# A running sum over tokens moved from VectorE to GpSimd in the first phase of a two-layer decoder kernel

## The chip, the cores and the metric

The kernel runs on one core of a Trainium2 chip. The metric is the device time of one execution in microseconds. Five engines take part, each with its own instruction stream: PE (TensorE) multiplies, DVE (VectorE), ACT (ScalarE) and POOL (GpSimd) work on rows in on-chip memory, SP (SyncE) issues transfers. They wait for one another only through semaphores written out by hand.

## The reference, cut to what matters

The whole computation is a decoder of two layers on x of 8 x 256 tokens of width 128, with attention, cross attention and an expert layer in each. The change lies in the first sublayer, a sliding-window attention with a memory that is trained for one step inside the kernel:

```
out_swa = sliding_window_attention([mem, x])
pred    = silu(k @ w1.T + b1) @ w2.T + b2          # k = [mem, x], 2560 rows
grads   = grad(0.5 * sum((pred - out_swa)**2))     # for w1, b1, w2, b2
w1, b1, w2, b2 = (1 - alpha) * old - theta * grads
out_mem = silu(k @ w1.T + b1) @ w2.T + b2          # with the updated weights
```

With z = k @ w1.T + b1 and dz the gradient with respect to z (rows are tokens, 512 columns), the gradient of b1 is the sum of dz over all tokens. That sum is what the change concerns.

## The kernel before, in words

Batches are taken two at a time, so there are four steps of 512 tokens, and a step is cut into four chunks of 128 tokens (c0 to c3). The first step has a fifth chunk, c4, of 64 rows, for the memory. The first phase, `swa_and_gradients(i)`, exists once for each engine, is written out for step 0 and looped over for steps 1 to 3; nothing of the later phases starts before the weights are updated, some 250 us into the run.

In a step, attention comes first, then the prediction and its error, then a loop over the chunks, in which the order is this:

- PE transposes z of a chunk and multiplies for its dh (`z_and_dh`, lines 1010 and 1011). It does this for c0, c1 and c2 ahead, and for c3 (c4) behind the gradients of c0 (c1).
- ACT makes th (tanh, line 1497) and ht (silu, line 1498). From c2 on it waits until PE has done the gradients of the chunk two before, because th and ht have two buffers.
- DVE makes sl in two instructions (lines 1773 and 1774), dz in a third (line 1775) and adds dz to the running sum `dz_sum` in a fourth (line 1777). The first two read two operands from SBUF; the third reads sl from SBUF and dh from a PSUM bank; the fourth reads two operands from SBUF.
- PE waits for dz and does the gradients of the chunk: lines 1021 (dz as weights, x moving), 1022 and 1023. They are called G0 to G4 below.

After the last chunk DVE adds three results of PE to running sums in lines 1779 to 1781 and signals `grads_added`, for which PE waits ahead of its second group of attention scores in the next step. Right behind its last gradients PE does the projections of the next step (lines 897, 898, 901), which ACT and DVE copy before the scores (line 918). After the fourth step PE sums `dz_sum` over its 128 rows (line 1033) for the update of b1.

POOL builds constants at the start. Its next work, `split_k(0)`, the splitting of keys into three bf16 parts (lines 811 to 813), waits for the keys of the second phase, which follow the update.

Of the kernel before, what the change touches and what calls it, by code (L numbers as in the profile page):

```python
# [16 lines left out]
ALU = mybir.AluOpType  # L17
# [3 lines left out]
P = 128  # L21
B, S, D = 8, 256, 128
NB = 2
STEPS = B // NB
T = NB * S
NC = T // P
QC = S // P
M = 64
# [48 lines left out]
def is_first(step):  # L77

    return isinstance(step, int) and step == 0


def wait_apart(eng, passed, sem, value):


    eng.wait_ge(sem, value)
    eng.sem_inc(passed.sem, 1)
# [30 lines left out]
def decoder_kernel(nc, a, out, parts_dram):  # L117
    with ExitStack() as ctx:
        def sb(name, shape, dt=F32, scope=ctx):
            return scope.enter_context(nc.sbuf_tensor(name, shape, dt))  # L120

        def signal(name, per=1, primed=0, extra=0):
            return Signal(ctx.enter_context(nc.semaphore(name)), per, primed, extra)
# [55 lines left out]
        passed = signal("passed")  # L179
# [3 lines left out]
        sums_zero = signal("sums_zero")  # L183
# [34 lines left out]
        sg_ready = signal("sg_ready", NC, extra=1)  # L218
        dz_ready = signal("dz_ready", NC, extra=1)
        grads_ready = signal("grads_ready", NC, extra=1)  # L220
        grads_added = signal("grads_added", 1)
        dve_a = signal("dve_a", 2 * NU + 2 * NC, extra=2 + 1 + 2)
        upd_pe = signal("upd_pe")
# [67 lines left out]
        o_T_ready = signal("o_T_ready")  # L291
        wo_ready = signal("wo_ready")
        x_plus = signal("x_plus")
        x_summed = signal("x_summed")
        var_m = signal("var_m", NB)
        rstd_m = signal("rstd_m", 2 * NB)
        x_norm_m = signal("x_norm_m", NC)
# [112 lines left out]
        dz_sum = sb("dz_sum", [P, HID], scope=scope_a)  # L410
# [12 lines left out]
        dz = sb("dz", [P, 2, HID], scope=stage)  # L423
# [126 lines left out]
        def chunks(i):  # L550

            return NC + (1 if is_first(i) else 0)

        def s_banks(u):
            return (bank[5], bank[6]) if u % 2 == 0 else (bank[0], bank[2])
# [3 lines left out]
        def zd_banks(c):  # L559
            return (bank[5], bank[4])[c % 2], (bank[6], bank[2], bank[7])[c % 3]  # L560
# [55 lines left out]
        def _(sp):  # L616
# [48 lines left out]
            def stack_k(i):  # L665
                sp.wait_ge(*k_saved.at(i))
                for s in range(2):
                    for r, (_, part) in enumerate(TERMS):
                        lo = (2 * r + s) * DH1
                        sp.dma_start(k_stack[lo:lo + DH1, :, s, :], of_heads(0, part)[DH1 * s:DH1 * (s + 1)]).then_inc(k_stacked.sem, 16)  # L670
# [85 lines left out]
        def _(pool):  # L756
# [42 lines left out]
            made.link(pool.tensor_copy(ident_b[:], ident[:]))  # L799
            made.close()  # L800

            def residual(i):

                pool.wait_ge(*x_norm_h.at(i))
                pool.tensor_tensor(x_res[:], X1, x_bo_rows[:].unsqueeze(1).to_broadcast([P, NC, P]), ALU.add).then_inc(x_plus.sem, 1)
# [16 lines left out]
            def mix(i, following):  # L822
                if following:
                    split_k(i + 1)
                    wait_apart(pool, passed, *sT_ready.at(i))
                    masks(i + 1)
                pool.wait_ge(*x_norm_m.at(i))
                pool.tensor_tensor(vT_all[:, bass.ds(i * T, T)], Xm[:].rearrange("p c d -> p (c d)"), Xm[:].rearrange("p c d -> p (c d)"), ALU.add).then_inc(x_twice.sem, 1)
                if following:
                    residual(i + 1)  # L830
                wait_apart(pool, passed, *slots_ready.at(i))
                for n in range(PAIRS):
                    pool.indirect_dma_start(expert_in, bass.IndirectOffsetOnAxis(slot_i[:, n:n + 1], 0), Xm[:, n % NC, :], None).then_inc(scattered.sem, 16)  # L833
# [52 lines left out]
        def _(pe):  # L886
# [142 lines left out]
                swa_and_gradients(i + 1)  # L1029

            pe.wait_ge(*grads_added.before(STEPS))
            for k in range(FC):
                pe.matmul(bank[5][:, k:k + 1], dz_sum[:, k * P:(k + 1) * P], ones[:, 0:1], start=True, stop=True)
            for k in range(FC):
# [667 lines left out]
        def _(dve):  # L1702
# [11 lines left out]
            def swa_and_gradients(i):  # L1714
                nu = chunks(i)
                chain = Chain(dve, dve_a, i)
                dve.wait_ge(*qk_ready.at(i))
                for h in range(2):
                    r = slice(DH0 * h, DH0 * h + DH0)
                    dve.tensor_copy(kpad[r, h, :, M:KW], bank[6][r].rearrange("p (b t) -> p b t", b=NB)).then_inc(k_copied.sem, 1)  # L1720

                def maxima(u):
                    b, c = units[u]
                    n, keys, s = (M, M, u % 2) if c is None else (P, KB, u % 2)
                    if u >= 2:
                        dve.wait_ge(*pT_a.at(i, u - 1))
                    wait_apart(dve, passed, *scores_a.at(i, u + 1))
                    mask = mem_mask if c is None else window
                    for h in range(H0):
                        src = s_banks(u)[h // 2][0:n, (h % 2) * KB:(h % 2) * KB + keys]  # L1730
                        last = dve.tensor_tensor_reduce(probs[0:n, s, h, 0:keys], src, mask[0:n, 0:keys], 1.0, NEG,
                                                        ALU.add, ALU.max, stats[0:n, s, h:h + 1])
                    chain.link(last)
                    dve.tensor_scalar(stats[0:n, s, 4:8], stats[0:n, s, 0:4], -float(DH0) ** -0.5, None, ALU.mult).then_inc(max_a.sem, 1)  # L1734

                def normalise(u):
                    n, keys, s = (M, M, u % 2) if units[u][1] is None else (P, KB, u % 2)
                    dve.wait_ge(*exp_a.at(i, u + 1))
                    chain.link(dve.reciprocal(stats[0:n, s, 12:16], stats[0:n, s, 8:12]))
                    dve.tensor_tensor(probs[0:n, s, :, 0:keys], probs[0:n, s, :, 0:keys],  # L1740
                                      stats[0:n, s, 12:16].unsqueeze(2).to_broadcast([n, H0, keys]), ALU.mult).then_inc(norm_a.sem, 1)

                maxima(0)
                maxima(1)
                normalise(0)
                for u, (b, c) in enumerate(units[:nu]):
                    s = u % 2
                    dve.wait_ge(*pT_a.at(i, u + 1))
                    if c is None:
                        dve.memset(probsT_b[:, s, 0:1], 0.0).then_inc(pTb_copied.sem, 1)  # L1750
                    else:
                        dve.tensor_copy(probsT_b[:, s], bank[4][0:WIN]).then_inc(pTb_copied.sem, 1)
                    if u + 2 < nu:
                        maxima(u + 2)
                    if u + 1 < nu:
                        normalise(u + 1)
                dve.wait_ge(*swa_ready.at(i, 1))
                dve.tensor_copy(vT_all[:, bass.ds(i * T, T)], bank[0][:]).then_inc(vT_copied.sem, 1)

                dve.wait_ge(*vT_copied.at(i))  # L1760
                dve.wait_ge(*pred_a.at(i))
                last = dve.scalar_tensor_tensor(eT[:, 0:T], bank[3][:], b2[:, 0:1], vT_all[:, bass.ds(i * T, T)], ALU.add, ALU.subtract)
                if is_first(i):
                    chain.link(dve.scalar_tensor_tensor(eT[:, T:T + M], bank[4][:, 0:M], b2[:, 0:1], vT_mem[:], ALU.add, ALU.subtract))
                    last = dve.tensor_scalar(eT[:, T:T + M], eT[:, T:T + M], float(B), None, ALU.mult)
                last.then_inc(e_ready.sem, 1)
                for c in range(chunks(i)):
                    n, s = (P if c < NC else M), c % 2
                    dve.wait_ge(*sg_ready.at(i, c + 1))
                    if c >= 2:  # L1770
                        dve.wait_ge(*grads_ready.at(i, c - 1))

                    chain.link(dve.scalar_tensor_tensor(sl[0:n, s], ht[0:n, s], -1.0, th[0:n, s], ALU.add, ALU.mult))
                    chain.link(dve.tensor_tensor(sl[0:n, s], ht[0:n, s], sl[0:n, s], ALU.subtract))
                    dve.scalar_tensor_tensor(dz[0:n, s], sl[0:n, s], 1.0, zd_banks(c)[1][0:n], ALU.add, ALU.mult).then_inc(dz_ready.sem, 1)
                    dve.wait_ge(*dz_ready.at(i, c + 1))
                    dve.tensor_tensor(dz_sum[0:n], dz_sum[0:n], dz[0:n, s], ALU.add)
                dve.wait_ge(*grads_ready.at(i))
                dve.tensor_tensor(grad_b[:], grad_b[:], bank[1][:, 0:1], ALU.add)
                dve.tensor_tensor(grad1[:], grad1[:], bank[0][:], ALU.add)  # L1780
                dve.tensor_tensor(grad2[:], grad2[:], bank[3][:], ALU.add).then_inc(grads_added.sem, 1)
                chain.close()
# [459 lines left out]
```

## Time and profile before

| | |
|---|---|
| times of three runs | 990.33, 993.28, 1000.54 us (median 993.28) |
| the profiled execution's own time | 990.89 us |
| its span | 989.2 us |
| busy in the span: PE, DVE, ACT, POOL | 725.4 (73%), 535.5 (54%), 384.3 (39%), 161.8 us (16%) |
| chain that ended last, by engine | PE 52%, DVE 25%, ACT 8%, issue 7% |
| POOL in the first 11 of 40 slices (24.7 us each), busy tenths | 93000000002 |
| PE's granted clock in the same slices, tenths | 98979989986 |

A busy share is an average over all phases. The first phase is the first ten slices; in it POOL has work in the first two alone. A granted clock of 1.00 is 2.4 GHz and 0.50 is 1.2 GHz. In the views by instruction a square bracket holds the time for which the engine stood idle before that instruction and what ended the idling.

### The profile page before, as it was taken

The page shows a single profiled execution, that of the slowest core. Times are in us where ns is not written, and L with a number is a line of the kernel's source. Part 1 is how long each engine was busy: PE and PEld are TensorE (multiplying, and loading weights), DVE is VectorE, ACT ScalarE, POOL GpSimd, SP SyncE. Part 2 cuts the span into 40 slices and gives each one's busy share as a digit, 9 for nine tenths or more (in the row PEclk, how much of TensorE's full clock was granted, in tenths as well). Part 3 has the DMA queues.
Part 4 walks back from the last instruction along what each step waited for, and adds up shares of the span by engine and source line. Part 5 has one row for each costly group of instructions (what it writes and reads, how often), then busy time and mean ns, then how long its engine had stood idle before and what let it go on. Part 6 is the DMA issues. An engine that isn't in the chain of part 4 may idle for free.

```text
span 989.2 us, 13689 instructions
## 1 busy us (share of the span) xinstructions
PE 725.4 (73%) x4459; PEld 466.5 (47%) x4459; DVE 535.5 (54%) x1947; ACT 384.3 (39%) x892; POOL 161.8 (16%) x206
## 2 busy tenths in 40 slices
PE   5788696877739968977977944999257668666765
PEld 3445353443214654653654733888135436344442
DVE  3445264554337936936938630111245885877865
ACT  3624445263114633533541532323024354353533
POOL 9300000000201014014013013000421411311010
PEclk9897998998668988998995976999688789788887
DMA  7600000100221072063051001321110200200000
GB/s 213 189 11 11 1 22 0 28 26 0 59 52 55 7 90 65 0 86 74 0 70 32 2 6 56 84 57 50 40 43 1 54 11 2 54 12 12 0 12 11
DMA packets 49242, 39.47 MB, mean 40 GB/s; under 512 B 11233, under 2 KB 42657, under 8 KB 49186
## 3 DMA queue, kind: packets, MB, share of 16 engines
q1 hardware_dynamic: 47138, 34.62, 15.7%
q0 software_dynamic: 2048, 4.20, 1.6%
q8 instruction: 24, 0.39, 0.2%
q14 instruction: 32, 0.26, 0.1%
HBM read 27.20 MB, written 11.60 MB: 39 GB/s over the span
## 4 chain that ended last, share of the span: by engine, by line
PE 52%; DVE 25%; ACT 8%; issue 7%; DMA 4%; SPq 2%; POOL 1%; DVEq 0%; ACTq 0%; POOLq 0%
PE bank L1243 4%; PE bank L1232 4%; PE bank L1345 4%; DVE R L2177 4%; DMA q_stack<-parts_dram 3%; PE bank L1126 2%; PE bank L1129 2%; PE bank L1128 2%; PE bank L1139 2%; PE bank L986 2%; PE bank L918 2%; PE bank L1046 2%; PE bank L1098 2%; DVE bank L1895 2%; PE bank L1053 2%
## 5 line engine op out<-in xcount | busy, mean ns | idle before, releaser
L1895 DVE CUSTOM_DVE_ANT_0 bank<-bank,add_q 128x256 f32<-128x256 f32 x256 | 100.2, 456 | 30.3 <-PE bank L1098 18.0
L1558 ACT ACTIVATE pT<-bank 128x512 f32<-128x512 f32 x128 | 76.1, 597 | 72.9 <-PE bank L1129 70.6
L1345 PE MATMUL bank<-XT,kpad 128*128 128x256 f32 (+1 forms) x256 | 60.7, 368 | 16.1 <-DVE cT L2119 16.1
L1098 PE MATMUL bank<-k_stack,q_stack 96*128 96x256 bf16 x256 | 52.4, 303 | 26.9 <-DMA q_stack<-parts_dram 20.1
L1126 PE MATMUL bank<-q_stack,k_stack 96*128 96x256 bf16 x256 | 70.5, 275 | 1.9 <-DVE mx L1895 1.9
L1128 PE MATMUL bank<-add_k,ident_b 128*128 128x256 bf16 x256 | 70.8, 277 | 0.0
L1129 PE MATMUL bank<-neg_max,head_sel 96*128 96x256 bf16 x256 | 70.6, 276 | 0.0
L1345 PEld LDWEIGHTS bank<-XT,kpad 128*128 128x128 f32 x256 | 49.7, 216 | 26.4 <-DVE cT L2119 18.1
L2119 DVE TENSOR_TENSOR cT<-bank,decay 128x384 f32<-128x384 f32 x64 | 35.1, 554 | 48.3 <-POOL decay L868 28.9
L1583 ACT ACTIVATE he<-bank 128x324 f32<-128x324 f32 x64 | 28.2, 440 | 69.7 <-PE bank L1232 64.2
L868 POOL TENSOR_SCALAR_AFFINE_SELECT decay<-decay 128x256 f32<-128x256 f32 x64 | 26.8, 419 | 159.9 <-ACT decay L1652 159.9
L1098 PEld LDWEIGHTS bank<-k_stack,q_stack 96*128 96x128 bf16 x256 | 25.4, 106 | 52.5 <-DMA q_stack<-parts_dram 18.3
L854 POOL DMA_INDIRECT pair_rows<-expert_out,spot_i x32 | 31.3, 977 | 106.9 <-DMA expert_out<-rows_y 93.5
L1988 DVE COPY rows_y<-bank 108x384 f32<-108x384 f32 x16 | 8.9, 557 | 67.1 <-PE bank L1243 67.1
L811 POOL TENSOR_TENSOR qr<-g,k_parts 128x512 f32<-128x512 f32 x4 | 5.1, 1273 | 239.2 <-ACT k_parts L1529 239.1
L1243 PEld LDWEIGHTS bank<-moe_w,he 128*108 128x108 f32 x384 | 42.8, 173 | 1.3
L1243 PE MATMUL bank<-moe_w,he 128*108 128x128 f32 x384 | 43.1, 273 | 0.0
L1232 PE MATMUL bank<-rowsT,moe_w 128*128 128x324 f32 x128 | 39.2, 462 | 3.3 <-DVE rowsT L1980 3.3
L1449 ACT ACTIVATE probs<-probs,stats 128x192 f32<-128x192 f32 (+1 forms) x68 | 29.6, 436 | 19.2 <-DVE stats L1734 19.2
L833 POOL DMA_INDIRECT expert_in<-Xm,slot_i x32 | 31.3, 977 | 34.9 <-DVE slot_i L1966 26.4
L1409 PE MATMUL bank<-ffn_w,XT 128*128 128x512 f32 x64 | 36.2, 649 | 0.3
L1895 DVE DVE_READ_ACCUMULATOR2_ANT mx<- 128x1 f32 x256 | 35.5, 139 | 0.2
(408 smaller groups left out, 1643.7 us busy)
## 6 DMA issues: line engine op xcount, KB each, us to landing
k_stack<-parts_dram SPq DMA_DIRECT2D x48, 64.0 KB
q_stack<-parts_dram SPq DMA_DIRECT2D x24, 128.0 KB, 7.8
expert_in<-no_rows SPq DMA_DIRECT2D x8, 324.0 KB, 4.1
rows<-expert_in SPq DMA_DIRECT2D x8, 324.0 KB
expert_out<-rows_y SPq DMA_DIRECT2D x8, 324.0 KB
moe_w<-in_L_ffn_w_dram SPq DMA_DIRECT2D x1, 2048.0 KB
parts_dram<-k_parts SPq DMA_DIRECT2D x4, 384.0 KB, 2.5
parts_dram<-q_parts SPq DMA_DIRECT2D x12, 128.0 KB, 1.7
```

The source lines that it names most:

```text
L1098: last = pe.matmul(q_bank(n)[:, c * S:(c + 1) * S], q_stack[:, h // 2, b * S + c * P:b * S + (c + 1) * P], k_stack[:, h // 2, h % 2, b * S ...
L1126: pe.matmul(dst, k_stack[:, h // 2, h % 2, b * S + c * P:b * S + (c + 1) * P], q_stack[:, h // 2, b * S:(b + 1) * S], start=True, stop=False)
L1128: pe.matmul(dst, ident_b[:], add_k[:, b * QC + c, :], start=False, stop=False)
L1129: last = pe.matmul(dst, head_sel[:, h % 8, :], neg_max[:, (n // 8) % 2, :], start=False, stop=True)
L1232: pe.matmul(bank[4 + n % 4][:, 0:HALF], moe_w1[:, e, k * P:(k + 1) * P], rowsT[:, e % 2, half * HALF:(half + 1) * HALF], start=True, stop= ...
L1243: last = pe.matmul(bank[2 + part][0:ROWS, t * P:(t + 1) * P], he[:, e % 2, k, col:col + ROWS], moe_w2[:, e, k, :], start=(k == 0), stop=(k ...
L1345: last = pe.matmul(c_bank(n)[:, lo:lo + width], kpad2[:, h, b * S + c * P:b * S + (c + 1) * P], XT[:, par, q0:q0 + width], start=True, sto ...
L1409: pe.matmul(bank[4 + n % 4][:], XT[:, par, c * P:(c + 1) * P], ffn_w[:, half * 512:(half + 1) * 512], start=True, stop=False)
L1558: act.activation(pT[:, g % 2, j], k_bank(n)[:].rearrange("p (c q) -> p c q", c=QC), ACT.Exp).then_inc(exp_ready.sem, 1)
L1895: last = dve.tensor_tensor_reduce(sc, sc, add_q[:, b * QC + c, :], 1.0, 2.0 * NEG, ALU.add, ALU.max, mx[:, c, h:h + 1])
L2119: dve.tensor_tensor(cT[:, g, j, :], c_bank(n)[:, 0:S + P], decay[:, n % DEEP, :], ALU.mult).then_inc(c_ready.sem, 1)
L2177: ins = dve.scalar_tensor_tensor(R[:, c, :], gl_act[:, (n + u) % 4, j * P:(j + 1) * P], fgate[:, c // QC, e:e + 1], X[:, par, c, :] if e = ...
```

## The change

The fourth DVE instruction of each chunk is taken out, and POOL does the same addition on the same tiles. POOL waits for dz, and for its own last addition; DVE waits for POOL's addition before it overwrites a buffer of dz (two chunks later), and before it adds up the gradients of the step; PE waits for it before it sums `dz_sum`. POOL's additions stand ahead of `split_k(0)` in its stream. A signal that nothing used, `x_summed`, goes.

```diff
+        dz_added = signal("dz_added", NC, extra=1)
...
-        x_summed = signal("x_summed")
...
         @block.gpsimd
...
+            def sum_dz(i):
+                for c in range(chunks(i)):
+                    n, s = (P if c < NC else M), c % 2
+                    wait_apart(pool, passed, *dz_ready.at(i, c + 1))
+                    if c > 0:
+                        pool.wait_ge(*dz_added.at(i, c))
+                    elif not is_first(i):
+                        pool.wait_ge(*dz_added.before(i))
+                    pool.tensor_tensor(dz_sum[0:n], dz_sum[0:n], dz[0:n, s], ALU.add).then_inc(dz_added.sem, 1)
+
+            pool.wait_ge(*sums_zero.at(0))
+            sum_dz(0)
+            with pool.Fori(0, STEPS - 1) as i:
+                sum_dz(i + 1)
...
         @block.tensor
...
             pe.wait_ge(*grads_added.before(STEPS))
+            pe.wait_ge(*dz_added.before(STEPS))
...
         @block.vector
...
                     if c >= 2:
                         dve.wait_ge(*grads_ready.at(i, c - 1))
+                        dve.wait_ge(*dz_added.at(i, c - 1))
...
-                    dve.wait_ge(*dz_ready.at(i, c + 1))
-                    dve.tensor_tensor(dz_sum[0:n], dz_sum[0:n], dz[0:n, s], ALU.add)
                 dve.wait_ge(*grads_ready.at(i))
+                dve.wait_ge(*dz_added.at(i))
                 dve.tensor_tensor(grad_b[:], grad_b[:], bank[1][:, 0:1], ALU.add)
```

## Rows read from the trace of the kernel before

**Rows 1.** DVE's costliest groups from 60 to 251 us: busy, mean ns | idle.
```profile
L1777 DVE TENSOR_TENSOR dz_sum<-dz_sum,dz 128x512 f32<-128x512 f32 (+1 forms) x17 | 11.7, 691 | 0.6
```

**Rows 2.** Chain that ended last, second step: start us, us, what.
```profile
128.93 1.10 PE bank L1021 x2
...
132.41 0.86 PE bank L1021 x2
...
134.96 0.60 ACT ht L1498
```

**Rows 3.** Instructions in order of time, DVE, second step: start us, us.
```profile
128.82 0.69 DVE L1777 TENSOR_TENSOR dz_sum<-dz_sum,dz 128x512 f32<-128x512 f32 x1
...
130.87 0.69 DVE L1775 SCALAR_TENSOR_TENSOR dz<-sl,bank 128x512 f32<-128x512 f32 x1
...
132.34 0.69 DVE L1773 SCALAR_TENSOR_TENSOR sl<-ht,th 128x512 f32<-128x512 f32 x1
...
135.58 0.69 DVE L1773 SCALAR_TENSOR_TENSOR sl<-ht,th 128x512 f32<-128x512 f32 x1 [0.37 <-ACT ht L1498]
...
140.02 0.15 DVE L1779 TENSOR_TENSOR grad_b<-grad_b,bank 128x1 f32<-128x1 f32 x1 [1.57 <-PE bank L1023]
```

**Rows 4.** The same view, ACT and PE (PEld is its weight load).
```profile
131.72 0.59 ACT L1498 ACTIVATE ht<-bank 128x512 f32<-128x512 f32 x1
131.81 0.19 PEld L1021 LDWEIGHTS bank<-dz,xtok 128*128 128x128 f32 x1 [0.24 <-DVE dz L1775]
...
134.54 1.12 PE L1021 MATMUL bank<-dz,xtok 128*128 128x512 f32 x2 [0.19 <-DVE dz L1775]
...
137.78 1.12 PE L1021 MATMUL bank<-dz,xtok 128*128 128x512 f32 x2 [1.03 <-DVE dz L1775]
```

**Rows 5.** The same view, first step.
```profile
70.99 0.69 DVE L1773 SCALAR_TENSOR_TENSOR sl<-ht,th 128x512 f32<-128x512 f32 x1 [0.37 <-ACT ht L1498]
...
74.56 0.68 DVE L1773 SCALAR_TENSOR_TENSOR sl<-ht,th 64x512 f32<-64x512 f32 x1 [0.70 <-ACT ht L1498]
...
76.72 1.12 PE L1021 MATMUL bank<-dz,xtok 64*128 64x512 f32 x2 [1.33 <-DVE dz L1775]
```

**Rows 6.** The same view, after the update, where POOL and DVE overlap.
```profile
254.05 1.21 DVE L1811 TENSOR_TENSOR fb_row<-ffn_b,fb_parts 1x1024 f32<-1x1024 f32 x1
254.61 0.62 ACT L1529 CAST k_parts<-g 128x512 bf16<-128x512 f32 x1
...
255.29 0.68 DVE L1812 CAST fb_m<-fb_row 1x1024 bf16<-1x1024 f32 x1
255.38 1.61 POOL L811 TENSOR_TENSOR qr<-g,k_parts 128x512 f32<-128x512 f32 x1 [221.97 <-ACT k_parts L1529]
256.01 1.26 DVE L1813 COPY fb_parts<-fb_m 1x1024 bf16<-1x1024 bf16 x1
...
257.16 0.61 POOL L812 CAST k_parts<-qr 128x512 bf16<-128x512 f32 x1 [0.17 <-POOL qr L811]
257.28 1.56 DVE L1814 TENSOR_TENSOR fb_parts<-fb_row,fb_m 1x1024 bf16<-1x1024 f32 x1
...
257.85 2.01 POOL L813 TENSOR_TENSOR k_parts<-qr,k_parts 128x512 bf16<-128x512 f32 x1
```

**Rows 7.** The same view, POOL alone, a step later.
```profile
301.94 1.16 POOL L811 TENSOR_TENSOR qr<-g,k_parts 128x512 f32<-128x512 f32 x1 [17.16 <-ACT k_parts L1529]
```

**Rows 8.** Busy time by stretch: us, PE, PEld, DVE, ACT, POOL, granted clock.
```profile
80.00:82.00 2.00, 2.00 (x4) 0.94 (x3) 1.70 (x8) 0.00 (x0) 0.00 (x0) 0.50 0.44 131
```

**Rows 9.** Chain that ended last, from projections to prediction, second and third step.
```profile
78.99 2.00 PE bank L897 x2
...
115.14 5.41 PE bank L986 x8
...
139.98 0.86 PE bank L897 x2
...
171.27 5.21 PE bank L986 x8
```

## The prediction

> **What bounds the kernel now.** I read the groups of instructions by line first, for the size of what is moved: 17 additions of 691 ns, 11.7 us of DVE's time [rows 1]. That is 1.2% of the profiled execution and the most that leaving them out can give. Then I read the chain that ended last through one chunk loop, that of the second step [rows 2]. The reader is to see which lines stand in it: DVE's three instructions of c0, PE's G0 at 128.93, the z of c3, G1 at 132.41, ACT's th and ht of c3, DVE's three of c3, and G3, which begins at 137.78 [rows 4]. Line 1777 isn't there. The instructions in order of time say why, addition by addition, and the third and fourth steps repeat the pattern:
>
> - Behind c0, the sum holds DVE from 128.82 [rows 3], so dz of c1 comes at 131.56 (130.87 + 0.69). But G1 stands behind G0 and the z of c3 in PE's stream, its weights load at 131.81 and its multiplication begins at about 132.4 [rows 2, 4]. PE has no use for an earlier dz.
> - Behind c1, the sum ends as c2 starts at 132.34; but ht of c2 ends at 132.31 (131.72 + 0.59) [rows 3, 4]. ACT was waiting for G0, whose buffers it needs. Without the sum c2 starts at the same time.
> - Behind c2, DVE stands idle for 0.37 us until ht of c3, which hangs on G1 [rows 3].
> - Behind c3, DVE waits 1.57 us for G3 in any case [rows 3].
>
> In the first step the same holds, with idle times of 0.37 us before c3 and 0.70 us before c4 [rows 5]. So DVE is loaded here, yet no addition lies on the path.
>
> **The change, part by part.**
>
> (a) The additions leave DVE: 17 x 0.691 us of busy time, 0 us of path. The cover is named above: PE's queue for c1, ACT for c2, c3 and c4, PE for the last. The bound on the other side is -11.7 us, if all of it were path.
>
> (b) POOL's addition. No row of before has it; the nearest is line 811, two f32 operands of 128x512 from SBUF, one f32 result, 1.16 us undisturbed [rows 7]. From its releaser's end (254.61 + 0.62 = 255.23) to its start at 255.38 pass 0.15 us [rows 6], and I take that for the hop. POOL has no other work here (the slices of the page show none until after the update). Four additions a step fit easily, as dz come at least 2 us apart. The last one would follow the dz for which G3 waits (137.78 [rows 4]), from about 137.9 to 139.0, and DVE's line 1779 starts at 140.02 for PE's sake [rows 3], so the new wait before line 1779 is covered by about 1 us. The wait before c2 and c3 is for an addition already done. Cost by itself: 0.
>
> (c) The waits: one more on DVE from c2 on and one before line 1779, one on PE once. All of them are already met when reached. SP and its transfers aren't touched, and `split_k(0)` behind POOL's loop waits for keys that come 5 us after the last addition. Cost 0.
>
> (d) Taking turns between DVE and POOL. This is where I find a price. Right after the update the two overlap once [rows 6]. POOL's line 811 starts at 255.38 while DVE's cast (line 1812) runs until 255.97; it takes 1.61 us in place of 1.16, until 256.99, or 1.02 us from the cast's end. DVE's copy (line 1813) starts at 256.01 and ends at 257.27, 0.28 us after line 811. Line 1814, with two SBUF operands like line 1811 (1.21 us), takes 1.56 and ends 1.07 us after POOL's line 812. POOL's line 813 takes 2.01 us, and ends 1.02 us after line 1814. Each waits for the other's end, and a waiting engine is served at the next end. The Trainium skill says it as a rule (SBUF — State Buffer, "SBUF: two separate sides"): the port pair that the two engines share is an exclusive lock, for a DVE instruction with two SBUF inputs too. The rows of this overlap agree; line 1775, with one operand in PSUM, is outside that rule, and no row here has POOL beside such an instruction of this shape.
>
> So I go through the second step again with turns of 1.16 us from POOL's free start, 1.02 us from a handover, and 0.55 us for a 0.69 us DVE instruction that had to wait (line 1814 needed 0.14 us less than line 1811 after its wait).
> - c1's line 1773 starts first, at about 128.7 in the sum's place, and ends at 129.40; POOL's first addition gets 129.40 to 130.42; line 1774 ends at 130.97, dz of c1 at 131.69. That is in time for the load at 131.81: G1 doesn't move.
> - POOL's second runs 131.84 to 133.00. c2's line 1773 wants 132.34, ends at 133.55 instead of 133.03; dz of c2 comes at 135.00 instead of 134.49, and G2 starts 0.5 us late (134.54 before); PE had 1.03 us to spare between G2 and G3 [rows 4].
> - POOL's third runs 135.15 to 136.31. c3's line 1773 wants 135.58, ends at 136.86 instead of 136.27. G3, which waits for dz of c3, is 0.59 us late, and with it the next step.
> In the first step c3 loses the same 0.59 us, but c4 starts from ACT, at 74.56, with POOL's fourth addition running 73.88 to 75.04: line 1773 ends 0.34 us late, and so does G4 [rows 5].
>
> The sum: 3 x 0.59 + 0.34 = +2.1 us. Bounds: 0, if the two don't disturb each other, and +5.8 us, if an addition took the 1.61 us of the disturbed line 811 each time (c3 1.49 us late in three steps, c4 1.3). I take +2.1, from the undisturbed row, since its tiles are the same size and type.
>
> One rule speaks against the change as such: the Trainium skill (Perfetto Trace Analysis, "Optimizing Scalar/DVE Operations") says that moving work between these two engines might not help, because of that port. By the rule alone, DVE would lose 1.02 and gain 0.69 us for each addition, 17 x 0.33 = +5.6 us; by the rows most of these turns fall into DVE's idle time or into PE's queue.
>
> **Sum against the times.** The profiled execution took 990.89 us, 1.7 more than its span; with +2.1 it would be 993.0. The runs shown have a median of 993.28 and spread from 990.33 to 1000.54. I take the middle of all four times, 992.1, as the level, and predict **994.2 us**.
>
> **The rivals.**
>
> 1. No turns: the additions are simply hidden. For it: line 1777 isn't on the path. Against it: [rows 6]. Time 992.1.
> 2. DVE's time is path after all, because something in the loop that I take for ACT or PE follows DVE. For it: c2 starts within 0.03 us of both. Against it: the idle times of DVE before c3 and c4. At most -11.7: 980.4, faster than before.
> 3. PE's clock falls more often. At 78.99, behind G4, before which PE had idled 1.33 us [rows 5], the granted clock went to 0.50, 1.2 GHz [rows 8]. From these projections to the prediction the second step took 36.15 us (78.99 to 115.14), the third 31.29 (139.98 to 171.27) [rows 9]. That is 4.9 us a step. With (d) PE idles about 0.5 us more before G2 and 0.1 more before G3. Where the clock falls in one more step, the time is 992.1 + 2.1 + 4.9 = 999.1; in two, 1004.0, slower by over 1%. It decides from the point where a G's wait brings PE as low as before 78.99. Against it: PE idled 1.03 us before G3 in the second step, and the projections behind it ran at full speed (line 897 at 0.86 us in place of 2.00 [rows 9]).
> 4. The same the other way: G4's idle time gets shorter (G3 now ends 0.6 us later, G4 starts 0.34 later), and the clock holds. 992.1 + 2.1 - 4.9 = 989.3.
> 5. POOL becomes the bound: an addition over some 2.2 us makes line 1779 late. Only the disturbed 2.01 us of line 813 comes near; then DVE's copies of the next projections wait. I fold it into rival 3's side, at under 3 us.
>
> **How the numbers follow.** Forecast (d) 0.50; rival 1 0.20; rival 2 0.05; rivals 3 and 5 0.15, half of it over 1%; rival 4 0.10. A measurement of this kernel can tell about 1% from no change, 9.9 us; most of the chance lies inside. Faster by over 1%: rival 2, 0.05. Slower by over 1%: half of rival 3 and some hundredths for a bigger hold in (d), 0.10. Same: 0.85. The range: down to 988, rival 4 with the lower level of the runs; up to 1001, one fall of the clock plus the upper end of (d) at nearly the same chance. Left out are rival 2 and two falls.
>
> **What would show it.** Right: line 1777 gone, POOL's 17 additions of 1.0 to 1.7 us; c2's and c3's line 1773 at 1.2 to 1.3 us where they were 0.69; G3 about 0.6 us later after ht of c3 in each step; line 1779 still released by PE. Wrong: these lines still at 0.69 us (rival 1); c3 earlier than its ht allowed before (rival 2); line 897 in the third or fourth step at 2 us (rival 3) or in the second at 1 us (rival 4); line 1779 released by POOL (rival 5).

## The result and the profile after

The changed kernel took 1000.22 us (median of 4 runs, 997.08 to 1003.78), the kernel before 991.81 us (4 runs); the ratio is 1.0085, 95% interval 1.0048 to 1.0121. That is inside the forecast range and on the forecast side, but 6.0 us above the 994.2 us forecast, and the difference is four times the +2.1 us of the sum. The profiled executions took 997.08 and 990.89 us, spans 995.2 and 989.2. Busy times by the page: DVE 535.3 us (535.5 before), though 17 instructions of 0.69 us are gone, POOL 184.7 (161.8).

First the costliest DVE groups of the changed kernel from 60 to 255 us (busy, mean ns | idle before), beside [rows 1]; line 1777 is gone, and lines 1773, 1774 and 1775 are now 1790, 1791 and 1792:

```profile
L1790 DVE SCALAR_TENSOR_TENSOR sl<-ht,th 128x512 f32<-128x512 f32 x16 | 16.8, 1051 | 21.4 <-ACT ht L1514 21.4
L1791 DVE TENSOR_TENSOR sl<-ht,sl 128x512 f32<-128x512 f32 x16 | 15.8, 988 | 0.6
...
L1792 DVE SCALAR_TENSOR_TENSOR dz<-sl,bank 128x512 f32<-128x512 f32 x16 | 11.0, 687 | 0.5
```

The two instructions with two SBUF operands went from 0.69 to 1.05 and 0.99 us on average; the one with a PSUM operand stayed. No run here puts POOL's addition beside that last one, so whether it would be held isn't shown. In the second step of the changed kernel, in order of time (start us, us, engine, line), the engines are seen taking turns; these rows answer to [rows 3, 4]:

```profile
125.71 0.69 DVE L1790 SCALAR_TENSOR_TENSOR sl<-ht,th 128x512 f32<-128x512 f32 x1 [5.17 <-ACT ht L1514]
...
127.77 0.68 DVE L1790 SCALAR_TENSOR_TENSOR sl<-ht,th 128x512 f32<-128x512 f32 x1
...
128.11 1.46 POOL L810 TENSOR_TENSOR dz_sum<-dz_sum,dz 128x512 f32<-128x512 f32 x1 [49.54 <-DVE dz L1792]
128.49 1.64 DVE L1791 TENSOR_TENSOR sl<-ht,sl 128x512 f32<-128x512 f32 x1
...
130.90 0.19 PEld L1036 LDWEIGHTS bank<-dz,xtok 128*128 128x128 f32 x1 [0.26 <-DVE dz L1792]
131.03 1.26 POOL L810 TENSOR_TENSOR dz_sum<-dz_sum,dz 128x512 f32<-128x512 f32 x1 [1.45 <-DVE dz L1792]
...
131.41 1.43 DVE L1790 SCALAR_TENSOR_TENSOR sl<-ht,th 128x512 f32<-128x512 f32 x1 [0.56 <-ACT ht L1514]
...
133.60 0.69 DVE L1792 SCALAR_TENSOR_TENSOR dz<-sl,bank 128x512 f32<-128x512 f32 x1
...
134.46 1.27 POOL L810 TENSOR_TENSOR dz_sum<-dz_sum,dz 128x512 f32<-128x512 f32 x1 [2.17 <-DVE dz L1792]
134.65 1.63 DVE L1790 SCALAR_TENSOR_TENSOR sl<-ht,th 128x512 f32<-128x512 f32 x1 [0.36 <-ACT ht L1514]
...
137.78 1.13 PE L1036 MATMUL bank<-dz,xtok 128*128 128x512 f32 x2 [1.23 <-DVE dz L1792]
137.91 1.27 POOL L810 TENSOR_TENSOR dz_sum<-dz_sum,dz 128x512 f32<-128x512 f32 x1 [2.17 <-DVE dz L1792]
...
140.03 0.16 DVE L1795 TENSOR_TENSOR grad_b<-grad_b,bank 128x1 f32<-128x1 f32 x1 [2.30 <-PE bank L1038]
```

Read it from the third addition: POOL starts at 134.46, 0.17 us after dz of c2; DVE's line 1790 for c3 starts at 134.65, is held until POOL's end at 135.73, and ends 0.55 us after that. It takes 1.63 us in place of 0.69, and G3 waits for it. That line also stands in the chain that ended last, with 0.70 us before (first row) and 1.64 us now:

```profile
135.58 0.70 DVE sl L1773
...
134.65 1.64 DVE sl L1790
136.31 0.70 DVE sl L1791
137.04 0.70 DVE dz L1792
137.78 1.13 PE bank L1036 x2
```

Single executions differ by more than the effect, so I measure the chunk loop by itself: from the start of c0's first DVE instruction to the start of the addition into `grad_b` (line 1779, 1795 after), in each of the four steps. For the second step that is 140.02 - 126.65 = 13.37 us before and 140.03 - 125.71 = 14.32 us after. The start before is this row, the others stand above and in [rows 3]:

```profile
126.65 0.69 DVE L1773 SCALAR_TENSOR_TENSOR sl<-ht,th 128x512 f32<-128x512 f32 x1 [5.24 <-ACT ht L1498]
```

In the table, "later" is each of the three later steps (they agree within 0.02 us, but for one of 13.52 in e8), "sum" all four:

| kernel | first step | later | sum | ratio to before |
|---|---|---|---|---|
| before | 16.97 | 13.37 | 57.08 | 1 |
| changed, first profile | 17.73 | 14.32 | 60.70 | 1.0085 (1.0048 to 1.0121) |
| e0 changed, again | 17.73 | 14.32 | 60.69 | 1.0071 (1.0042 to 1.0100) |
| e1 nobody sums | 17.06 | 13.38 | 57.19 | 1.0024 (0.9997 to 1.0052) |
| e2 POOL only writes | 16.96 | 13.38 | 57.10 | 1.0017 (0.9994 to 1.0039) |
| e3 POOL reads one operand | 18.19 | 13.38 | 58.32 | one run |
| e4 one addition deferred | 17.49 | 13.96 | 59.38 | 1.0038 (1.0007 to 1.0069) |
| e6 POOL twice as long | 21.48 | 17.00 | 72.47 | one run |
| e7 three buffers, DVE adds | 15.52 | 12.77 | 53.83 | one run |
| e8 three buffers, POOL adds | 16.82 | 13.43 | 57.20 | one run |
| e9 as e7, timed | 15.52 | 12.76 | 53.81 | 0.9869 (0.9829 to 0.9909) |
| e10 three buffers, DVE reordered | 15.92 | 12.76 | 54.21 | 0.9888 (0.9837 to 0.9939) |
| e11 three buffers, POOL only writes | 15.45 | 11.62 | 50.31 | one run |

### The profile page after: what moved, and what is told of

The parts are those of the page before. It is cut to its first block, busy times and chain, and to the rows that moved or that the text cites. A ratio compares the mean times of both kernels' runs of the same rounds, so it can differ in the third digit from the quotient of the medians.

```text
span 995.2 us, 13733 instructions
## 1 busy us (share of the span) xinstructions
PE 723.3 (73%) x4459; PEld 466.1 (47%) x4459; DVE 535.3 (54%) x1930; ACT 384.6 (39%) x892; POOL 184.7 (19%) x223
## 4 chain that ended last, share of the span: by engine, by line
PE 51%; DVE 24%; issue 9%; ACT 8%; DMA 4%; POOL 2%; SPq 1%; DVEq 0%; ACTq 0%; POOLq 0%
PE bank L1259 4%; PE bank L1248 4%; PE bank L1361 4%; DVE R L2193 3%; DMA q_stack<-parts_dram 3%; PE bank L1142 2%; PE bank L1001 2%; PE bank L1155 2%; PE bank L1145 2%; PE bank L1144 2%; PE bank L933 2%; DVE bank L1911 2%; PE bank L1114 2%; PE bank L1062 2%; PE bank L1069 2%
## 5 line engine op out<-in xcount | busy, mean ns | idle before, releaser
L810 POOL TENSOR_TENSOR dz_sum<-dz_sum,dz 128x512 f32<-128x512 f32 (+1 forms) x17 | 22.7, 1335 | 196.0 <-DVE dz L1792 196.0
```

## The experiments

**e0: the changed kernel again.** No edit.

> The changed kernel as it is, timed again for a closer ratio. The direct price of the turns, read from its first profile, is 0.94 us at line 1790 of c3 in three steps and 0.84 us at c4: 3.7 us, 0.37% of 992. Theory (turns alone): ratio 1.003 to 1.006, and line 1790 of c3 at 1.6 us again. Rival (a second cost in the later phases, such as the 2.4 us that the last expert-less step of the second phase was longer in the first profile): ratio 1.007 to 1.010, and the later phases again 2 us longer.

The loops repeated to 0.01 us in the sum: 60.69 - 57.08 = +3.61 us. The ratio, 1.0071, is 7.0 us with an interval of 4.2 to 9.9 us (of 993.19), so it lies at the lower end of the rival's expectation, its interval reaches into both, and its lower end lies a little above the loops' price. The rival's other sign came too: the stretch that it names took 69.37 us, 3.4 longer than before. But it took 69.74 us in e1 as well, where nothing is added (see "What stays open").

**e1: is DVE's addition path?**

```diff
-                    dve.wait_ge(*dz_ready.at(i, c + 1))
-                    dve.tensor_tensor(dz_sum[0:n], dz_sum[0:n], dz[0:n, s], ALU.add)
```

> The kernel before without line 1777: nobody adds up dz, so the update of b1 gets no gradient. If DVE's additions lie off the path, as the prediction has it: ratio 0.998 to 1.002, G3 begins as late behind ht of c3 as before (2.2 us). If they are path (rival 2): up to 11.7 us faster, ratio 0.988, and G3 earlier.

Nothing was won: the loop stays at 13.38 us, and the time isn't shorter (1.0024, just above the expected 0.998 to 1.002). Two rows of its second step show where the 0.69 us went:

```profile
131.18 0.69 DVE L1773 SCALAR_TENSOR_TENSOR sl<-ht,th 128x512 f32<-128x512 f32 x1 [1.51 <-ACT ht L1498]
...
134.41 0.69 DVE L1773 SCALAR_TENSOR_TENSOR sl<-ht,th 128x512 f32<-128x512 f32 x1 [1.10 <-ACT ht L1498]
```

Before c2 DVE idled not at all and now 1.51 us, the two additions of c0 and c1; before c3 it idled 0.37 and now 1.10, one addition more. Both times it waits for ACT's ht. Rival 2 is out.

**e2: the same waits, nearly the same length, but POOL reads nothing.**

```diff
+        spare = sb("spare", [P, 1280], scope=scope_a)
...
-                    pool.tensor_tensor(dz_sum[0:n], dz_sum[0:n], dz[0:n, s], ALU.add).then_inc(dz_added.sem, 1)
+                    pool.memset(spare[0:n], 0.0).then_inc(dz_added.sem, 1)
```

(POOL's waits for `dz_added` are counted apart, as its wait for dz is.)

> The changed kernel with POOL's addition replaced by a fill of 1280 columns of a tile of its own, about 1.26 us, with all waits and signals kept; nothing is summed. Theory (the two engines take turns at what an instruction reads): a fill reads nothing from SBUF, so line 1790 of c2 and c3 and line 1791 of c1 are back at 0.69 us, and the ratio is 0.998 to 1.002. Rival (the new waits and hops, or any POOL instruction at work): c3's line 1790 stays at 1.6 us or starts late by as much, ratio as that of the changed kernel.

DVE is back at 0.69 us beside a POOL instruction of 1.16:

```profile
123.90 1.16 POOL L811 MEMSET spare<- 128x1280 f32 x1 [45.51 <-DVE dz L1793]
124.21 0.69 DVE L1792 TENSOR_TENSOR sl<-ht,sl 128x512 f32<-128x512 f32 x1
...
129.52 1.16 POOL L811 MEMSET spare<- 128x1280 f32 x1 [2.48 <-DVE dz L1793]
130.37 0.69 DVE L1791 SCALAR_TENSOR_TENSOR sl<-ht,th 128x512 f32<-128x512 f32 x1 [1.10 <-ACT ht L1515]
...
132.76 1.16 POOL L811 MEMSET spare<- 128x1280 f32 x1 [2.08 <-DVE dz L1793]
```

Line 1791 (1792 here) of c1 runs wholly beside a fill, and c3's line 1790 (1791 here) starts while one runs; c2's starts after its fill. So neither the new waits nor a busy POOL cost anything; what costs is that both read. The time agrees: the interval of this ratio, up to 1.0039, ends below that of e0, from 1.0042. The Trainium skill has this condition (SBUF — State Buffer, "SBUF: two separate sides"): a DVE instruction with two SBUF inputs competes only with a GpSimd instruction that reads SBUF. The rows agree: 0.69 beside the fill, 1.64 beside the addition.

**e3: POOL reads for half as long.** (POOL's waits for `dz_added` are counted apart as in e2.)

```diff
-                    pool.tensor_tensor(dz_sum[0:n], dz_sum[0:n], dz[0:n, s], ALU.add).then_inc(dz_added.sem, 1)
+                    pool.tensor_copy(dz_sum[0:n], dz[0:n, s]).then_inc(dz_added.sem, 1)
```

> The changed kernel with POOL's addition replaced by a copy of dz into dz_sum (one operand read, about 0.61 us in place of 1.26); the sum is left out. Theory (a turn lasts as long as POOL's instruction): POOL's third starts 0.17 us after dz of c2 and ends 0.78 after it, c3's line 1790 wants to start 0.36 after it, so it ends some 0.3 us late (0.95 to 1.0 us in place of 1.63), and a chunk loop of the later steps, from c0's line 1790 to line 1795, takes 13.65 us (before 13.37, changed 14.32). c4 isn't touched. Rival (a fixed price for any POOL instruction that reads): c3's line 1790 at 1.6 us, 14.3 us.

The turn did shrink, but my number was wrong: c3 lost nothing, the loop is 13.38 us.

```profile
126.93 0.98 DVE L1791 TENSOR_TENSOR sl<-ht,sl 128x512 f32<-128x512 f32 x1
...
133.09 0.69 DVE L1790 SCALAR_TENSOR_TENSOR sl<-ht,th 128x512 f32<-128x512 f32 x1 [1.10 <-ACT ht L1514]
```

c1's line 1791 takes 0.98 in place of 1.64. With the short copy c2 isn't held at all, so its dz comes early, and c3 starts 1.10 us after it, 0.2 us after POOL is done. I had taken the gap of 0.36 us from the changed kernel, where c2 was itself 0.74 us late. The turns build on one another: a hold at c2 moves POOL's third addition further onto c3. (The first step's 18.19 us hold a stretch at half clock, granted 0.50 at 78 to 82 us; c4's rows are at 0.69.)

**e4: one addition moved out of the way.**

```diff
-                    wait_apart(pool, passed, *dz_ready.at(i, c + 1))
+                    wait_apart(pool, passed, *dz_ready.at(i, min(c + 2, chunks(i)) if c >= chunks(i) - 2 else c + 1))
```

> The changed kernel, with the addition of the last but one chunk held back until dz of the last chunk is there; then POOL does two in a row, while DVE has nothing to do but wait for PE. All 17 additions are made. Theory (turns, and only where DVE's wait is path): line 1790 of c3 (c4 in the first step) at 0.69 us, 3.7 us won back, about 0.5 us lost again at line 1795, which waits for POOL in each step: ratio to before 0.999 to 1.003. Rival (a cost elsewhere): ratio as that of the changed kernel.

```profile
133.32 1.43 DVE L1790 SCALAR_TENSOR_TENSOR sl<-ht,th 128x512 f32<-128x512 f32 x1 [0.57 <-ACT ht L1514]
...
136.56 0.69 DVE L1790 SCALAR_TENSOR_TENSOR sl<-ht,th 128x512 f32<-128x512 f32 x1 [0.36 <-ACT ht L1514]
...
138.87 2.60 POOL L810 TENSOR_TENSOR dz_sum<-dz_sum,dz 128x512 f32<-128x512 f32 x2 [4.67 <-DVE dz L1792]
...
140.79 1.02 PE L912 MATMUL bank<-xin,w_L_attn_wqT 128*128 128x512 f32 x2
...
141.58 0.15 DVE L1795 TENSOR_TENSOR grad_b<-grad_b,bank 128x1 f32<-128x1 f32 x1 [2.89 <-POOL dz_sum L810]
```

c3 is at 0.69 us again, while c2 still has its 1.43: so in these steps c3's hold alone was path. From c0's first DVE instruction to PE's projections of the next step pass 13.17 us, as before (14.11 to 14.13 in the changed kernel). Line 1795 now waits for POOL, 0.59 us per step, and that isn't path where a step follows: from the second step's c0 to the third's pass 54.81 us, before as here. The ratio, 1.0038, is above the expected 0.999 to 1.003, lies between that of e2 and that of the changed kernel, and its interval overlaps both; the loops decide, not the time.

**e6: POOL reads for twice as long.**

```diff
+        spare = sb("spare", [P, 2, HID], scope=scope_a)
...
-                    pool.tensor_tensor(dz_sum[0:n], dz_sum[0:n], dz[0:n, s], ALU.add).then_inc(dz_added.sem, 1)
+                    pool.tensor_tensor(spare[0:n], dz_sum[0:n].unsqueeze(1).to_broadcast([n, 2, HID]), dz[0:n, s].unsqueeze(1).to_broadcast([n, 2, HID]), ALU.add).then_inc(dz_added.sem, 1)
```

> The changed kernel with an addition over 1024 columns (the same operands read twice, written to a tile of its own), about 2.4 us; the sum is left out. Theory: every turn is twice as long, and now c1's too is late for G1: a chunk loop of the later steps at 16 to 18 us in place of 14.32, 8 to 13 us in all over the changed kernel. Rival (a fixed price): 14.3 us, as the changed kernel.

POOL's instruction takes 2.6 us here and the loop 17.00 us, 2.68 more than the changed kernel's in each later step and 11.8 in all; one run took 1008.78 us against 988.51 beside it. The price goes with the time for which POOL reads. At this length every chunk behind c0 is held:

```profile
134.73 2.62 POOL L811 TENSOR_TENSOR spare<-dz_sum,dz 128x1024 f32<-128x1024 f32 x1 [1.45 <-DVE dz L1793]
135.18 2.72 DVE L1792 TENSOR_TENSOR sl<-ht,sl 128x512 f32<-128x512 f32 x1
```

**e7 to e11: what if DVE were the bound?** ACT's wait covers the additions, so I took the wait away, by a third buffer of th, ht, sl and dz (s = c % 3; ACT and DVE wait for the gradients three chunks back). First with the additions on DVE, then on POOL:

```diff
-        dz = sb("dz", [P, 2, HID], scope=stage)
+        dz = sb("dz", [P, 3, HID], scope=stage)
...
-                    if c >= 2:
-                        act.wait_ge(*dz_ready.at(i, c - 1))
-                        act.wait_ge(*grads_ready.at(i, c - 1))
+                    if c >= 3:
+                        act.wait_ge(*dz_ready.at(i, c - 2))
+                        act.wait_ge(*grads_ready.at(i, c - 2))
```

> The kernel before with three buffers of th, ht, sl and dz in place of two, so that ACT waits for the gradients three chunks back. The prediction says that ACT's wait for G0 and G1 covers DVE's additions; without that wait DVE should be the bound: 15 instructions at 0.72 us up to dz of c3, loop of 12.9 to 13.2 us in the later steps (13.37 before), and DVE without idle time between c0 and c3. If PE's order is the bound instead: 13.37, as before.

> The changed kernel with three buffers. If the move pays wherever DVE is the bound: 12 DVE instructions, loop at 12.2 us, PE's gradients back to back. If the turns eat it: each of c1, c2 and c3 loses about 0.95 us to a turn, dz of c3 about 11.3 us after c0's start, loop at 13.4 to 13.8 us, no better than three buffers with the additions on DVE.

With DVE adding, the loop is 12.77 us, a little better than expected, and DVE has no idle time between c0 and c3. With POOL adding it is 13.43 us: each of c1, c2 and c3 has one instruction of 1.64 us, as in these rows of e8.

```profile
124.13 1.64 DVE L1791 TENSOR_TENSOR sl<-ht,sl 128x512 f32<-128x512 f32 x1
...
127.12 1.64 DVE L1791 TENSOR_TENSOR sl<-ht,sl 128x512 f32<-128x512 f32 x1
...
130.12 1.64 DVE L1791 TENSOR_TENSOR sl<-ht,sl 128x512 f32<-128x512 f32 x1
```

A hold of 0.95 us replaces an addition of 0.69: even where DVE is the bound, the move loses 0.66 us a step. e11 puts the fill of e2 in the place of POOL's addition there; no sum is made.

> The changed kernel with three buffers and POOL's addition replaced by the fill of the same length; no sum. It shows what the move would be worth where DVE is the bound and the engines didn't take turns: 12 DVE instructions, dz of c3 at 8.5 us, PE's gradients back to back; loop at 11.8 to 12.3 us (12.77 with the additions on DVE, 13.43 with POOL's). If it stays at 12.8 or more, DVE isn't the bound of the three-buffer loop.

The loop is 11.62 us, somewhat below the expected 11.8: the move would be worth 12.77 - 11.62 = 1.15 us a step if the two engines didn't take turns.

e9 timed the three buffers with DVE's additions, and e10 ordered DVE's three instructions anew (the diff is against e9):

> Three buffers with the additions on DVE, once more and timed. Its loops were 57.08 - 53.83 = 3.2 us shorter than before in all, and PE's clock fell less often in that one profile. Theory (loops alone): ratio 0.995 to 0.998. If the better clock comes with the tighter loop each time: 0.988 to 0.994.

> As the last, but DVE's three instructions are ordered anew: (th - 1) * dh, which needs no ht, then (ht - 1) times that, then 2 dh minus that. The first can start when th is there, 0.5 us before ht. If DVE's instructions are the bound, the loop from DVE's first start stays at 12.8 us and that start comes 0.5 us earlier after th: 4 x 0.5 = 2 us less than three buffers alone. If PE's order is the bound, nothing.

```diff
-                    act.activation(th[0:n, s], zd_banks(c)[0][0:n], ACT.Tanh, scale=0.5)
+                    act.activation(th[0:n, s], zd_banks(c)[0][0:n], ACT.Tanh, scale=0.5).then_inc(th_ready.sem, 1)
...
-                    dve.wait_ge(*sg_ready.at(i, c + 1))
+                    dve.wait_ge(*th_ready.at(i, c + 1))
...
-                    chain.link(dve.scalar_tensor_tensor(sl[0:n, s], ht[0:n, s], -1.0, th[0:n, s], ALU.add, ALU.mult))
-                    chain.link(dve.tensor_tensor(sl[0:n, s], ht[0:n, s], sl[0:n, s], ALU.subtract))
-                    dve.scalar_tensor_tensor(dz[0:n, s], sl[0:n, s], 1.0, zd_banks(c)[1][0:n], ALU.add, ALU.mult).then_inc(dz_ready.sem, 1)
+                    chain.link(dve.scalar_tensor_tensor(sl[0:n, s], th[0:n, s], -1.0, zd_banks(c)[1][0:n], ALU.add, ALU.mult))
+                    dve.wait_ge(*sg_ready.at(i, c + 1))
+                    chain.link(dve.scalar_tensor_tensor(sl[0:n, s], ht[0:n, s], -1.0, sl[0:n, s], ALU.add, ALU.mult))
+                    dve.scalar_tensor_tensor(dz[0:n, s], zd_banks(c)[1][0:n], 2.0, sl[0:n, s], ALU.mult, ALU.subtract).then_inc(dz_ready.sem, 1)
```

e9 is faster than the kernel before: 0.9869, or 13 us, below both of its expectations, of which its interval reaches the better (0.988 to 0.994). The loops are only 3.3 us of that; the rest isn't accounted for by any row of the loop (see below). In e10 the loop from DVE's first start is the same 12.76 us, and that start comes 0.63 us after ACT's th started, where in e7 it came 1.11 us after: 0.48 us a step, as expected. In the time it doesn't show; the intervals of e9 and e10 overlap.

## Why the prediction was right, and where a size was off

The mechanism was right; in the sum of (d) the hold was too short. That the time, 1000.22 us, lies inside the range is in part luck: the range reached up to 1001 for one more fall of the clock, and between the loops no time was lost to the clock in all (see rivals 3 and 4).

- **(a) DVE's additions are off the path**: right, shown by e1 and by the idle times of DVE there.
- **(b), (c) POOL's addition and the new waits cost nothing by themselves**: right, shown by e2, which keeps them all. Line 1795 is still released by PE in the changed kernel. The addition takes 1.26 us, not the 1.16 of [rows 7].
- **(d) taking turns**: the mechanism is right, shown by e2, e3, e4 and e6. The sum's main term was too small: c3 ends 0.94 us late, not 0.59, and c4 0.83 (1.51 - 0.68, first row below), not 0.34. The loops give 60.70 - 57.08 = +3.62 us against my +2.1. Two things were off. POOL's addition is 0.1 us longer. And c2's dz is later than I had it (line 1790 took 1.43 us, where I had 0.69 + 0.52 = 1.21), so c3 is ready 0.36 us after that dz and not 0.58, and waits through more of POOL's third turn; lines 1790 at 1.43 and 1.63 us are above the 1.2 to 1.3 that I named as the sign: 0.17 of hop + 1.27 of POOL - 0.36 + 0.55 = 1.63 us. Both come from the one size: c1 is late by 0.1 us more than predicted, c2 by 0.2 and c3 by 0.35, since each of POOL's three turns is 0.1 us longer than I had it. c1 went as predicted but for that: line 1791 ends 1.64 us after its start (1.54 predicted), and the weights of G1 still load in time. In the first step the turn of c3 fell on its line 1791 (1.64 us) and not on line 1790, for POOL's third addition starts 0.55 us after its dz there; c4's turn is path as predicted. The other estimate, 17 x 0.33 = +5.6 us, counted holds that aren't path: c1 and c2 lose 0.95 and 0.74 us in each step, and e4 shows that by themselves they cost nothing.
- **Rival 1** (no turns) is out by the rows of the changed kernel, **rival 2** by e1, **rival 5** by the released line 1795.
- **Rivals 3 and 4** (PE's clock): rival 3's sign didn't come, lines 912 and 913 ran at full speed behind the later steps (0.86 us in the chain, as in [rows 9]). Rival 4's did: behind G4, before which PE now idled 1.21 us (1.33 before), the projections ran at full speed (second row below, against 2.00 us in [rows 9]); the granted clock was 1.00 from 76 to 90 us, where before it had been 0.50 at 80 to 82. But from 92 to 98 us it was at 0.50 in the same step, as before from 94, so the stretch from the first loop to the second took 46.29 us against 47.62: 1.3 us were won, not 4.9. The next two such stretches gave that back (42.73 and 41.53 us, before 41.44 and 41.35), so between the loops the first phase is as long as before: 130.55 against 130.41 us.

```profile
74.19 1.51 DVE L1790 SCALAR_TENSOR_TENSOR sl<-ht,th 64x512 f32<-64x512 f32 x1 [0.47 <-ACT ht L1514]
...
79.32 1.12 PE L912 MATMUL bank<-xin,w_L_attn_wqT 128*128 128x512 f32 x2
```

Falls of the clock between the loops come and go between executions with the same loops. In e1's profile (granted 0.50 at 80 to 82, 94 to 98 and 152 to 156 us) the work after the update started 3.2 us later than before (POOL's first split of keys, 258.6 against 255.4) with loops 0.1 us longer; in e2's (1.00 from 76 to 98 us) it started 5.2 us earlier (250.2).

**What stays open.** The timed difference, 7.0 to 8.4 us with lower ends of 4.2 and 4.8, is more than the loops' 3.6. Against e2, which has all waits and a POOL instruction nearly as long but no turns, the changed kernel is slower by 1.0071 - 1.0017, or 5.4 us; from the two intervals I estimate 1.8 to 9.0 us for that, which holds 3.6. So the times don't demand a second cost of the addition, and don't rule one out.

Behind the loops the same code takes different times. From the addition into `grad_b` in the fourth step to the end of the span pass 739.7 us before, 742.3 changed, 749.4 in e0, 749.9 in e1, 746.7 in e2 and 733.5 in e9. One part of it the traces name. The last stretch of the second phase, from the third to the last of POOL's additions into `vT_all`, took 65.97 us before, 68.35 changed, 69.74 in e1 (where nothing is added) and 65.56 in e9. In that stretch PE waits once for a transfer into `q_stack` (us in total, times, longest; before, changed, e1, e9):

```profile
PE bank L1098 <- DMA q_stack<-parts_dram: 2.2, 1, 2.2
PE bank L1114 <- DMA q_stack<-parts_dram: 5.5, 1, 5.5
PE bank L1098 <- DMA q_stack<-parts_dram: 5.0, 1, 5.0
PE bank L1098 <- DMA q_stack<-parts_dram: 1.2, 1, 1.2
```

Over all 13 profiles that wait is 1.2 to 6.2 us and the stretch 65.56 to 70.11; the profile of before has the second shortest of both. So the 2.4 us by which the stretch is longer in the changed kernel's first profile can't be put down to the addition. Why the transfer lands later in some executions isn't shown.

Of e9's 13 us, its profile has 3.3 in the loops and 6.2 behind them (733.5 against 739.7); the mean granted clock was 0.868 to 0.878 in five of its six runs and 0.852 to 0.868 in the 11 of the kernel before. No run shows whether the third buffer brings that with it.

## What to carry to other kernels

Before moving an elementwise step to the other of these two engines, look for an overlap of the two in the trace, and count not the step's own time but which instructions with two SBUF operands stand within its length, and which of them the next engine waits for. Here an instruction that another engine's wait covered gave nothing when removed (e1), and cost when it came back as a turn; the wait itself (two buffers instead of three) was the thing to change, worth 3.3 us in the loops (e9).

## What the runs showed of the hardware that I had not expected

- That a waiting POOL addition gets its turn at the end of DVE's running instruction I had taken from [rows 6]; it does so even though DVE's next one follows by 0.03 to 0.04 us and wants the same: in the changed kernel POOL waits from 128.11, DVE's line 1790 ends at 128.45, POOL ends at 129.57, and line 1791, started at 128.49, ends at 130.13. In the 41 cases in the loops of the changed kernel, e0, e4, e6 and e8 where POOL had to wait, DVE never got two turns in a row.
- A POOL instruction that only writes, of 1.16 us, left DVE's two-operand instructions at 0.69 us (e2, e11).
- In the two kernels profiled twice (changed and e0, e7 and e9) the chunk loops repeat within 0.02 us, while whole executions of one kernel differ by up to 1.6% (985.75 to 1001.30 us in 33 runs of the kernel before, all but the longest below 998.8).
